# The causal mask of the row-maximum pass added by VectorE instead of TensorE, and the attention loops written out

## The chip, the cores and the metric

The kernel runs on one core of a Trainium2 chip. The time is that of one execution on the device, in microseconds (us); lower is better.

## The reference

The input is x, two sequences of 1,024 tokens with 256 features. Three sublayers follow each other: a mixture of experts (8 experts, 2 chosen for each token), causal attention (16 heads of 16 features, 4 key/value heads, rotary positions and a linear distance penalty per head), and the same mixture of experts again. Of the attention, this matters here:

```python
scores = jnp.einsum('bhqd,bhkd->bhqk', q, k) * scale
scores = scores + alibi[None]
causal = pos[None, :] > pos[:, None]
scores = jnp.where(causal[None, None], -jnp.inf, scores)
weights = jax.nn.softmax(scores, axis=-1)
out = jnp.einsum('bhqk,bhkd->bhqd', weights, v)
```

A key that lies ahead of its query takes no part. The softmax subtracts each row's maximum before the exponential.

## The kernel before

The program runs in the order expert layer a (`ffn`), `project` (queries, keys, values, split into bfloat16 parts), `attend`, `project_out`, expert layer b (`ffn`). Only `attend` and one load in `project` are touched.

`attend` works through 8 groups: 2 sequences times 4 key/value heads, each with its 4 query heads. For each group it makes two passes over the scores. The **row-maximum pass** takes 48 pieces (12 shapes of 128 to 512 key columns by 4 heads): TensorE multiplies a piece into one of 3 PSUM buffers `mscore` (line 1293). Where the piece ends on the diagonal, 32 times of 48, a second product of an identity and the constant `future` adds -1e30 above the diagonal of its last 128 columns (line 1297). VectorE reduces the piece to one negated maximum per row (line 1421). The maxima, as two bfloat16 numbers, are turned by TensorE (`turn_shifts`, line 1338), copied to `shiftT` (line 1446) and written by SyncE's DMA queue into two rows of the query operand `qt` (line 1234), so that the second pass's product subtracts them. The **exponential pass** takes 48 transposed pieces: TensorE multiplies into one of 2 PSUM buffers `score` (lines 1309 and, for its own mask, 1312), ScalarE takes the exponential into `probs` (line 1406), and after each four heads TensorE multiplies them with the values in float32 (`v_round`, line 1329). Four such pieces make a round; a group has 12 rounds, numbered 0 to 11 here.

TensorE does both passes in one instruction stream. The order is written out: after each exponential piece of group n, `maxima` yields the maximum pieces of group n + 1 (and the first 9 of n + 2) that are due, and VectorE follows the same list. Each engine takes its instructions in order, so TensorE at a maximum piece whose buffer isn't yet reduced also holds back the scores that ScalarE waits for. The 48 maximum pieces of group 0 run ahead of everything (the first pass below), with nothing beside them.

Groups 1 to 5 are one run-time loop on TensorE and on VectorE (`Fori`); ScalarE, GpSimd and SyncE have loops of their own. Groups 0, 6 and 7 are written out in TensorE's and VectorE's code. In a loop, the values that semaphores are waited for and the addresses hang on n and are worked out by register instructions between the others. Group 7 takes no maxima at all, and group 6 those of group 7 alone, in its rounds 0 to 9.

After group 0's shifts SyncE issues, in order: the loads of the second sequence's keys and queries, a reload of X (2 MB), the load of the output weights `wo` (line 1249), and only then group 1's shifts.

## Time and profile before

| | |
|---|---|
| Median of 3 runs | 1073.27 us (1070.84 to 1075.65) |
| Profiled execution, span | 1069.0 us |
| Expert layer a and `project` | 0 to 400.6 us |
| First pass (maxima of group 0) | 400.6 to 431.8 us, with the first shifts |
| Groups 0 to 7 (first exponential of each to the next) | 40.1, 37.9, 35.8, 35.8, 35.8, 35.7, 33.5, then to about 719 us |
| `project_out` and expert layer b | the rest |

For the profiled execution the page gives the span from the first to the last instruction and no device time of its own; the median of the runs is 4.3 us above that span. TensorE is PE, its weight loads PEld, VectorE DVE, ScalarE ACT and GpSimd POOL in the rows, and a q behind a name is that engine's queue of instructions. Matmuls and VectorE's instructions overlap their neighbours, so that a sum of durations is more than the time that they take; the time from one start to the next is what one costs.

### The profile page before, as it was taken

How to read it: one execution, taken by the hardware profiler on the slowest of the kernel's cores; microseconds unless marked ns; L12 is line 12 of the kernel's file. 1: busy time of each engine (PE TensorE's matmuls, PEld its weight loads, DVE VectorE, ACT ScalarE, POOL GpSimd, SP SyncE). 2: the span in 40 equal slices, each digit the busy share in tenths (PEclk: the TensorE clock that was granted, in tenths of full speed). 3: DMA queues.
4: the chain of work that ended last, by engine and by line, in shares of the span. 5: the costliest groups of instructions: out<-in, count | busy, mean ns of one | idle time of the engine just before them, and what ended most of it. 6: DMA issues, size and time to landing. Idle time of an engine off the chain costs nothing. (4 is left out here: it accounts for less than half of the span.)

```text
span 1069.0 us, 22853 instructions
## 1 busy us (share of the span) xinstructions
PE 923.4 (86%) x7726; PEld 724.2 (68%) x7726; DVE 641.3 (60%) x1736; ACT 493.5 (46%) x1123; POOL 236.3 (22%) x198
## 2 busy tenths in 40 slices
PE   6599999999983848979999999877879999999994
PEld 6489999999982632333444344326769999999994
DVE  6765566655424768757777777307765755567540
ACT  6144344543433430545656666663524454444540
POOL 0133343433420450000000000000014333443322
PEclk9999999999995875889999999998569999999997
DMA  9232454324417168950000000001804433544324
GB/s 330 98 92 49 116 128 117 86 62 118 89 21 208 38 148 110 124 115 2 0 1 1 0 0 1 1 1 26 299 26 124 118 79 68 123 123 118 78 26 104
DMA packets 60607, 90.04 MB, mean 84 GB/s; under 512 B 7793, under 2 KB 53105, under 8 KB 59953
## 3 DMA queue, kind: packets, MB, share of 16 engines
q1 hardware_dynamic: 45200, 68.43, 23.2%
q0 software_dynamic: 15360, 20.98, 11.6%
q8 instruction: 30, 0.49, 0.2%
q14 instruction: 17, 0.13, 0.0%
HBM read 67.90 MB, written 26.21 MB: 88 GB/s over the span
## 5 line engine op out<-in xcount | busy, mean ns | idle before, releaser
L1406 ACT ACTIVATE a_probs<-a_score 128x512 f32<-128x512 f32 (+3 forms) x384 | 174.1, 490 | 134.6 <-PE a_score L1312 102.1
L1421 DVE TENSOR_REDUCE a_piecemax<-a_mscore 128x1 f32<-128x512 f32 (+3 forms) x384 | 193.4, 551 | 64.1 <-PE a_mscore L1297 33.4
L1293 PE MATMUL a_mscore<-kt,qt 104*128 (+3 forms) x384 | 129.8, 357 | 19.6 <-SPq L1238 15.2
L1309 PE MATMUL a_score<-qt,kt 104*128 (+3 forms) x384 | 127.8, 339 | 16.8 <-ACT a_probs L1406 7.1
L702 DVE SCALAR_TENSOR_TENSOR hlo_a<-up_a,hhi_a 128x320 fp32r<-128x320 f32 x128 | 62.1, 490 | 85.5 <-ACT hhi_a L526 84.7
L702 DVE SCALAR_TENSOR_TENSOR hlo_b<-up_b,hhi_b 128x320 fp32r<-128x320 f32 x128 | 62.1, 490 | 85.3 <-ACT hhi_b L526 84.6
L1309 PEld LDWEIGHTS a_score<-qt,kt 104*128 (+1 forms) x384 | 37.1, 97 | 108.4 <-ACT a_probs L1406 54.6
L442 PE MATMUL down_a<-w2hi_a,hhi_a 128*128 128x256 f32 x320 | 92.2, 288 | 0.0
L442 PE MATMUL down_b<-w2hi_b,hhi_b 128*128 128x256 f32 x320 | 92.2, 288 | 0.0
L442 PE MATMUL down_b<-w2hi_b,hlo_b 128*128 128x256 f32 x320 | 90.5, 283 | 0.0
L442 PE MATMUL down_a<-w2hi_a,hlo_a 128*128 128x256 f32 x320 | 90.5, 283 | 0.0
L442 PE MATMUL down_a<-w2lo_a,hhi_a 128*128 128x256 f32 x320 | 90.5, 283 | 0.0
L442 PE MATMUL down_b<-w2lo_b,hhi_b 128*128 128x256 f32 x320 | 90.5, 283 | 0.0
L526 ACT ACTIVATE hhi_a<-up_a 128x320 fp32r<-128x320 f32 x128 | 56.0, 437 | 59.6 <-PE up_a L422 56.3
L526 ACT ACTIVATE hhi_b<-up_b 128x320 fp32r<-128x320 f32 x128 | 56.0, 437 | 59.5 <-PE up_b L422 55.7
L422 PE MATMUL up_a<-xthi_a,w1hi_a 128*128 128x320 f32 x256 | 82.2, 321 | 1.3 <-DVE xtlo_a L694 1.3
L422 PE MATMUL up_b<-xthi_b,w1hi_b 128*128 128x320 f32 x256 | 82.1, 321 | 1.3 <-DVE xtlo_b L694 1.3
L1329 PE MATMUL a_oT<-a_probs,a_vg 128*32 128x512 f32 (+3 forms) x768 | 82.7, 504 | 0.0
L303 POOL DMA_INDIRECT xe_b<-normalised,row_in_b x40 | 39.4, 985 | 188.3 <-DVE nrow_out_b L650 178.5
L314 POOL DMA_INDIRECT accumulated<-ysb_a,row_out_a x40 | 62.6, 1565 | 79.7 <-ACT ysb_a L535 74.8
L314 POOL DMA_INDIRECT accumulated<-ysb_b,row_out_b x40 | 62.7, 1568 | 79.0 <-ACT ysb_b L535 74.2
L422 PE MATMUL up_a<-xtlo_a,w1hi_a 128*128 128x320 f32 x256 | 80.2, 313 | 0.0
(266 smaller groups left out, 2216.0 us busy)
## 6 DMA issues: line engine op xcount, KB each, us to landing
w1raw_a<-in_L_ffn_w SPq DMA_DIRECT2D x8, 1024.0 KB, 6.5
w2raw_a<-in_L_ffn_w SPq DMA_DIRECT2D x8, 1024.0 KB, 5.7
w1raw_b<-in_L_ffn_w SPq DMA_DIRECT2D x8, 1024.0 KB, 6.8
w2raw_b<-in_L_ffn_w SPq DMA_DIRECT2D x8, 1024.0 KB, 5.6
q_parts<-p_parts SPq DMA_DIRECT2D x4, 768.0 KB, 3.9
qt<-q_parts SPq DMA_DIRECT2D x6, 512.0 KB, 19.9
qt<-q_parts SPq DMA_DIRECT2D x6, 384.0 KB, 14.9
X<-in_L_attn_x SPq DMA_DIRECT2D x4, 512.0 KB, 5.7
```

Of the source, the lines that this page charges most:

```text
L303: pool.indirect_dma_start(out=xe[:, r, :], out_offset=None, in_=xn_dram[:, :], in_offset=bass.IndirectOffsetOnAxis(ap=row_in[:, r:r + 1], ...
L314: pool.indirect_dma_start(out=acc[:, :], out_offset=bass.IndirectOffsetOnAxis(ap=row_out[:, r:r + 1], axis=0), in_=ysb[:, r, :], in_offset ...
L422: mm = pe.matmul(o, w[:, k, f * P:(f + 1) * P], x[:, a:a + HALFCAP], start=(n == 0), stop=(n == 3 * KD - 1))
L442: mm = pe.matmul(o, h[:, f, r * P:(r + 1) * P], w[:, f, :], start=(n == 0), stop=(n == 3 * KF - 1))
L526: act.activation(hhi[:, f, c * HALFCAP:(c + 1) * HALFCAP], up[i % 4][:, 0:HALFCAP], ACT.Relu).then_inc(hhi_ok, 1)
L702: dve.scalar_tensor_tensor(hlo[:, f, a:a + HALFCAP], up[i % 4][:, 0:HALFCAP], 0.0, hhi[:, f, a:a + HALFCAP].bitcast(F32), ALU.max, ALU.sub ...
L1293: mm = pe.matmul(mscore[m % NM][:, 0:w], qt[:, n * GROUP + hh, i * P:(i + 1) * P], kt[:, n, k0:k0 + w], start=True, stop=True)
L1309: mm = pe.matmul(score[s % NS][:, 0:w], kt[:, n, j * P:(j + 1) * P], qt[:, n * GROUP + hh, q0:q0 + w], start=True, stop=True)
L1329: mm = pe.matmul(oT[2 * HD * hh:2 * HD * (hh + 1), q0:q0 + w], vg[:, j, :], probs[t % 2][hh][:, 0:w], start=(j == 0), stop=(j == (BANK * ( ...
L1406: act.activation(probs[t % 2][hh][:, 0:w], score[s % NS][:, 0:w], ACT.Exp).then_inc(expd, 1)
L1421: dve.tensor_reduce(piecemax[:, hh, t:t + 1], mscore[m % NM][:, 0:MAX_PIECES[t][2]], AX.X, ALU.max, negate=True).then_inc(reduced, 1)
```

## The change

In the row-maximum pass the diagonal pieces no longer get a mask product on TensorE. VectorE adds a slice of a new float32 constant `ahead` (128 by 512, zeros and -1e30) and takes the maximum in one call, `tensor_tensor_reduce`, whose sum goes to a new buffer `masked` and whose maximum goes to `piecemax`. The other 16 pieces keep their reduction. The maxima are no longer negated there but in `finish_shifts`, whose four small instructions stay four. The exponential pass keeps its mask. All run-time loops of `attend` are written out for all engines. `ahead` is one more load of 256 KB in `project`'s queue.

```diff
         @block.tensor  (max_piece)
-                last = k0 + w == (i + 1) * P
...
                 mm = pe.matmul(mscore[m % NM][:, 0:w], qt[:, n * GROUP + hh, i * P:(i + 1) * P],
                                kt[:, n, k0:k0 + w], start=True, stop=True)
-                if last:
-
-                    mm = pe.matmul(mscore[m % NM][:, w - P:w], identb[:, :], future[:, :], start=False,
-                                   stop=True, skip_group_check=True)
                 mm.then_inc(mscored, 1)
...
         @block.vector  (reduce_piece)
-                dve.tensor_reduce(piecemax[:, hh, t:t + 1], mscore[m % NM][:, 0:MAX_PIECES[t][2]], AX.X,
-                                  ALU.max, negate=True).then_inc(reduced, 1)
+                i, k0, w = MAX_PIECES[t]
+                src, dst = mscore[m % NM][:, 0:w], piecemax[:, hh, t:t + 1]
+                if k0 + w == (i + 1) * P:
+                    dve.tensor_tensor_reduce(masked[:, m % NM, 0:w], src, ahead[:, BANK - w:BANK], 1.0, NEG, ALU.add,
+                                             ALU.max, dst).then_inc(reduced, 1)
+                else:
+                    dve.tensor_reduce(dst, src, AX.X, ALU.max).then_inc(reduced, 1)
...
         finish_shifts
-                                  ALU.min).then_inc(s_fin, 1)
+                                  ALU.max).then_inc(s_fin, 1)
...
-                dve.tensor_copy(shiftb[:, 0, :, :], shift[:, :, :]).then_inc(s_fin, 1)
+                dve.tensor_scalar(shiftb[:, 0, :, :], shift[:, :, :], -1.0, None, ALU.mult).then_inc(s_fin, 1)
...
-            with pe.Fori(1, GROUPS - 2) as n:
+            for n in range(1, GROUPS - 2):
                 group(n, 2, True)
...
-            with act.Fori(1, GROUPS) as n:
+            for n in range(1, GROUPS):
                 group(n, True)
...
-            with dve.Fori(1, GROUPS - 2) as n:
+            for n in range(1, GROUPS - 2):
                 group(n, 2, True)
...
         project, @block.sync
             sp.dma_start(future[:, :], consts["future"]).then_inc(s_load, 16)
+            sp.dma_start(ahead[:, :], consts["ahead"]).then_inc(s_load, 16)
...
         constants
+    c["ahead"] = np.where(np.arange(BANK)[None, :] - (BANK - P) > r[:, None], NEG, 0.0).astype(np.float32)
```

What the new code makes of VectorE's stream, at the start of the first pass, before the change:

```order
L1476 MEMSET a_shiftb 128x32
L1421 TENSOR_REDUCE a_piecemax<-a_mscore 128x1 [waits a_mscored,a_blank]
L1421 TENSOR_REDUCE a_piecemax<-a_mscore 128x1 [waits a_mscored] x47
L1430 COPY a_shift<-a_piecemax 128x4x4 [waits a_reduced]
L1431 TENSOR_TENSOR a_shift<-a_piecemax 128x4x4
L1436 CAST a_shiftb<-a_shift 128x32 [waits a_fin]
L1438 TENSOR_TENSOR a_shiftb<-a_shift,a_shiftb 128x32 [waits a_fin]
```

and after it (an ISA row that reads `a_mscore` and `a_ahead` is the addition with its running maximum, the ISA row behind it writes the maximum out):

```order
L1480 MEMSET a_shiftb 128x32
L1424 TENSOR_REDUCE a_piecemax<-a_mscore 128x1 [waits a_mscored,a_blank]
L1424 TENSOR_REDUCE a_piecemax<-a_mscore 128x1 [waits a_mscored] x3
L1421 ISA a_masked,a_piecemax<-a_mscore,a_ahead 128x128 [waits a_mscored]
L1421 ISA a_piecemax 128x1
L1421 ISA a_masked,a_piecemax<-a_mscore,a_ahead 128x128 [waits a_mscored]
L1421 ISA a_piecemax 128x1
L1421 ISA a_masked,a_piecemax<-a_mscore,a_ahead 128x128 [waits a_mscored]
```

The call is two instructions: 32 of a group's 48 reductions become a pair, so that 48 instructions become 80.

On TensorE, at the end of round 0 of a group in the loop, before the change (ISA and REGISTER_ALU rows are the register instructions; L1221 is the helper `wait`):

```order
L1309 ISA
L1309 MATMUL a_score<-qt,kt 128x512
L1312 MATMUL a_score<-a_identb,a_future 128x128
L1221 REGISTER_ALU
L1293 ISA
L1293 MATMUL a_mscore<-kt,qt 128x256
L1297 MATMUL a_mscore<-a_future,a_identb 128x128
L1327 ISA
L1329 MATMUL a_oT<-a_probs,a_vg 32x128 x4
```

and the same place of group 1 after it, from one piece earlier to the next round's first score:

```order
L1306 MATMUL a_score<-qt,kt 128x512
L1309 MATMUL a_score<-a_identb,a_future 128x128
L1294 MATMUL a_mscore<-kt,qt 128x512
L1306 MATMUL a_score<-qt,kt 128x512
L1309 MATMUL a_score<-a_identb,a_future 128x128
L1294 MATMUL a_mscore<-kt,qt 128x256
L1326 MATMUL a_oT<-a_probs,a_vg 32x128 x4
L1306 MATMUL a_score<-qt,kt 128x512
```

The register instructions are gone, and so is the mask product behind the 256-column maximum piece; the scores' own mask (L1309 after, L1312 before) stays.

## Rows read from the trace of the kernel before

**Rows 1.** Span and DMA rate, from the page (40 slices).

```profile
span 1069.0 us, 22853 instructions
...
GB/s 330 98 92 49 116 128 117 86 62 118 89 21 208 38 148 110 124 115 2 0 1 1 0 0 1 1 1 26 299 26 124 118 79 68 123 123 118 78 26 104
```

**Rows 2.** Attention by stretch (windows): busy us (instructions), clock, DMA share, GB/s.

```profile
509.70:545.50 35.80, 34.26 (x266) 14.62 (x266) 26.22 (x57) 22.78 (x50) 0.47 (x2) 1.00 0.00 0
...
652.80:686.20 33.40, 31.91 (x254) 13.06 (x251) 22.02 (x48) 22.23 (x50) 0.47 (x2) 1.00 0.01 1
686.20:721.00 34.80, 27.36 (x194) 8.46 (x192) 2.04 (x6) 22.37 (x51) 0.24 (x1) 0.95 0.00 1
```

**Rows 3.** Waits in four looped groups, 510 to 652 us: waiter, releaser, us, times, longest.

```profile
ACT a_probs L1406 <- PE a_score L1312: 35.3, 64, 1.6
PEld a_score L1309 <- issue: 26.2, 59, 0.8
```

**Rows 4.** Waits in group 6, 653 to 686 us.

```profile
PEld a_mscore L1293 <- DVE a_piecemax L1421: 0.5, 2, 0.3
...
PEld a_score L1309 <- issue: 0.4, 2, 0.2
```

**Rows 5.** VectorE's timeline in the first pass: start, length in us, instructions merged.

```profile
416.80 8.19 DVE L1421 TENSOR_REDUCE a_piecemax<-a_mscore 128x1 f32<-128x512 f32 x16 [0.24 <-PE a_mscore L1297]
```

**Rows 6.** VectorE by shape, 401 to 425 us.

```profile
L1421 DVE TENSOR_REDUCE a_piecemax<-a_mscore 128x1 f32<-128x512 f32 x24 | 14.7, 680 | 1.0 <-PE a_mscore L1293 0.6 <-PE a_mscore L1297 0.2
...
L1421 DVE TENSOR_REDUCE a_piecemax<-a_mscore 128x1 f32<-128x128 f32 x8 | 2.0, 285 | 0.2
```

**Rows 7.** VectorE's timeline in the projection: two other kinds of instruction.

```profile
332.27 0.38 DVE L45 BATCH_NORM_AGGREGATE p_mv<-p_stats 128x2 f32<-128x6 f32 x4
...
369.03 2.47 DVE L1066 TENSOR_TENSOR p_terms<-p_half,p_tables 128x512 f32<-128x512 f32 x4
```

**Rows 8.** ScalarE's timeline, looped group 3.

```profile
545.53 2.34 ACT L1406 ACTIVATE a_probs<-a_score 128x512 f32<-128x512 f32 x4 [0.84 <-PE a_score L1312]
...
572.14 0.87 ACT L1406 ACTIVATE a_probs<-a_score 128x384 f32<-128x384 f32 x2 [1.03 <-PE a_score L1312]
...
579.01 0.55 ACT L1406 ACTIVATE a_probs<-a_score 128x128 f32<-128x128 f32 x2 [0.86 <-PE a_score L1312]
```

**Rows 9.** ScalarE's timeline, written-out group 6 and the start of 7.

```profile
652.76 2.23 ACT L1406 ACTIVATE a_probs<-a_score 128x512 f32<-128x512 f32 x4 [0.75 <-PE a_score L1312]
...
675.47 2.24 ACT L1406 ACTIVATE a_probs<-a_score 128x512 f32<-128x512 f32 x4
678.74 1.85 ACT L1406 ACTIVATE a_probs<-a_score 128x384 f32<-128x384 f32 x4 [1.03 <-PE a_score L1312]
...
686.21 1.08 ACT L1406 ACTIVATE a_probs<-a_score 128x512 f32<-128x512 f32 x2 [0.89 <-PE a_score L1312]
```

**Rows 10.** ScalarE's timeline, group 7.

```profile
707.39 1.75 ACT L1406 ACTIVATE a_probs<-a_score 128x512 f32<-128x512 f32 x3
```

**Rows 11.** ScalarE's timeline, group 0 and the first exponential of group 1.

```profile
457.87 1.91 ACT L1406 ACTIVATE a_probs<-a_score 128x384 f32<-128x384 f32 x4 [0.95 <-PE a_score L1312]
...
464.05 1.28 ACT L1406 ACTIVATE a_probs<-a_score 128x128 f32<-128x128 f32 x4 [0.73 <-PE a_score L1312]
471.87 0.60 ACT L1406 ACTIVATE a_probs<-a_score 128x512 f32<-128x512 f32 x1 [6.54 <-PE a_score L1312]
```

**Rows 12.** TensorE's timeline, group 0: scores of 128 columns and their masks.

```profile
463.97 0.22 PE L1293 MATMUL a_mscore<-kt,qt 104*128 104x128 bf16 x1
464.02 0.22 PE L1297 MATMUL a_mscore<-a_future,a_identb 128*128 128x128 bf16 x1
```

**Rows 13.** SyncE's and TensorE's timelines between groups 0 and 1.

```profile
433.17 29.82 SPq L1249 DMA_DIRECT2D wo<-in_L_attn_Wo  x1
463.34 1.41 SPq L1234 DMA_DIRECT2D qt<-a_shiftT  x2
...
471.07 0.58 PE L1309 MATMUL a_score<-qt,kt 104*128 x1 [5.48 <-DMA qt<-a_shiftT]
```

More of the change, by code:

```diff
@@ L786, in project @@
         NW = V0 + NK
-        identf, identb, future = held
+        identf, identb, future, ahead = held
         tables = sb("p_tables", [P, 4, SEQ], F32)
@@ L902, in _ @@
                     sp.wait_ge(s_store[i][n], 16 * CHUNKS // 2)
-            sp.wait_ge(s_load, 16 * (4 + PARTS + sum(MEETS)))
+            sp.wait_ge(s_load, 16 * (5 + PARTS + sum(MEETS)))
         @block.gpsimd
@@ L1145, in sem @@
             return ctx.enter_context(nc.semaphore(name))
-        identf, identb, future = held
+        identf, identb, future, ahead = held
         vg = sb("a_vg", [P, QT_TILES, 2 * HD], F32)
@@ L1155, in attend @@
         shiftT = sb("a_shiftT", [SHIFT_ROWS * GROUP * QT_TILES, P], BF16)
+        masked = sb("a_masked", [P, NM, BANK], F32)
         osb = sb("a_osb", [P, 2 * BANK], F32)
@@ L1233, in shifts @@
                 for s in range(SHIFT_ROWS):
-                    sp.dma_start(qt[PROWS + s:PROWS + s + 1, bass.ds(n * GROUP, GROUP), :].rearrange(
+                    sp.dma_start(qt[PROWS + s:PROWS + s + 1, n * GROUP:(n + 1) * GROUP, :].rearrange(
                         "o h (i q) -> o (h i) q", q=P), shiftT[s * R:(s + 1) * R, :]).then_inc(shift_in, 16)
@@ L1249, in _ @@
                     sp.dma_start(wraw[:, :, :], Wo.rearrange("(k p) n -> p k n", p=P)).then_inc(x_in, 16)
-                with sp.Fori((b - 1) * KV_HEADS + 1, b * KV_HEADS - 1) as n:
+                for n in range((b - 1) * KV_HEADS + 1, b * KV_HEADS - 1):
                     shifts(n)
@@ L1257, in _ @@
                 shifts(b * KV_HEADS)
-            with sp.Fori((BATCH - 1) * KV_HEADS + 1, GROUPS) as n:
+            for n in range((BATCH - 1) * KV_HEADS + 1, GROUPS):
                 shifts(n)
@@ L1278, in _ @@
             set_v(0)
-            with pool.Fori(1, GROUPS) as n:
+            for n in range(1, GROUPS):
                 set_v(n)
@@ L1408, in _ @@
             group(0, False)
-            with act.Fori(1, GROUPS) as n:
+            for n in range(1, GROUPS):
                 group(n, True)
@@ L1431, in finish_shifts @@
                 dve.tensor_tensor(shift[:, :, H:QT_TILES], two[:, :, :, 0], two[:, :, :, 1],
-                                  ALU.min).then_inc(s_fin, 1)
+                                  ALU.max).then_inc(s_fin, 1)
                 dve.wait_ge(s_fin, 4 * n + 2)
                 wait(dve, misc_shift, n)
-                dve.tensor_copy(shiftb[:, 0, :, :], shift[:, :, :]).then_inc(s_fin, 1)
+                dve.tensor_scalar(shiftb[:, 0, :, :], shift[:, :, :], -1.0, None, ALU.mult).then_inc(s_fin, 1)
                 dve.wait_ge(s_fin, 4 * n + 3)
-                dve.tensor_tensor(shiftb[:, 1, :, :], shift[:, :, :], shiftb[:, 0, :, :],
-                                  ALU.subtract).then_inc(s_fin, 1)
+                dve.scalar_tensor_tensor(shiftb[:, 1, :, :].rearrange("p h i -> p (h i)"),
+                                         shift[:, :, :].rearrange("p h i -> p (h i)"), -1.0,
+                                         shiftb[:, 0, :, :].rearrange("p h i -> p (h i)"),
+                                         ALU.mult, ALU.subtract).then_inc(s_fin, 1)
                 dve.wait_ge(s_fin, 4 * n + 4)
@@ L1455, in write_out @@
                 dve.wait_ge(s_rsum, 2 * n + c + 1)
-                d = attended[:, c * H:(c + 1) * H, bass.ds(n * GROUP * HD, GROUP * HD)]
+                d = attended[:, c * H:(c + 1) * H, n * GROUP * HD:(n + 1) * GROUP * HD]
                 dve.tensor_tensor(d.rearrange("p i (h d) -> p i h d", h=GROUP), m[:, :, :, 0:HD],
@@ L1642, in program @@
                     mid.enter_context(nc.sbuf_tensor("a_identb", [P, P], BF16)),
-                    mid.enter_context(nc.sbuf_tensor("a_future", [P, P], BF16)))
+                    mid.enter_context(nc.sbuf_tensor("a_future", [P, P], BF16)),
+                    mid.enter_context(nc.sbuf_tensor("a_ahead", [P, BANK], F32)))
             q_dram = nc.dram_tensor("q_parts", [BATCH, PARTS, 2, HALF, HEADS, SEQ], BF16).ap()
```

## The prediction

> **What bounds the kernel now.** I read the stretches of attention first, since nothing else is changed but one load. A looped group takes 35.8 us; TensorE is busy in 34.3 of them, VectorE in 26.2, ScalarE in 22.8, and the granted clock is 1.00, the 2.4 GHz level [rows 2]. So no engine is full by its own work alone, and I went to the waits. In four looped groups ScalarE waited 35.3 us for scores, and TensorE's weight loads for scores started late by 26.2 us, 59 times, with nothing in the profile to wait for ("issue") [rows 3]. In the written-out group 6 that item is 0.4 us [rows 4]. These are the register instructions of the loop. The bound is a chain: ScalarE frees a score buffer, TensorE computes the next score, with maximum pieces in between, then the round's value products, then the next score. What TensorE does outside this chain costs nothing.
>
> Two places are bound otherwise. In the first pass VectorE runs without a gap: 16 reductions in 8.19 us [rows 5]. And group 1 starts late: SyncE's queue is stuck for 29.82 us in the issue of `wo`, then issues group 1's shifts at 463.34, and TensorE stands 5.48 us until they have landed [rows 13], though group 0's last round had begun at 464.05 [rows 11]. That backlog starts when the first pass is done; so it moves with the first pass, and group 0's own pace has 5.5 us of slack.
>
> **The loops written out.** I compare rounds of equal work. Rounds 0 to 8: 545.53 to 572.14, 26.6 us, in looped group 3 [rows 8], and 652.76 to 678.74, 26.0 us, in group 6 [rows 9]: 0.6 us. Rounds 9 and 10 of group 6 lack maxima, so I take those of group 0, which has them all: 457.87 to 464.05, 6.2 us [rows 11], against 572.14 to 579.01, 6.9 us [rows 8]: 0.7 us. Round 11 has no counterpart; I add nearly nothing. That is 1.35 us for each of five groups: **-6.8 us**. It is far less than the 6.5 us of "issue" per group (26.2 / 4), as most of that lies beside ScalarE's work. Neither row has a gap at the loop's seam: ScalarE's idle time before a group's first exponential is 0.84 us in the loop [rows 8] and 0.89 between groups 6 and 7, with no loop [rows 9].
>
> The Trainium skill (Runtime: NRT & Kernel Launch, Instruction fetch mechanics) says that a taken branch out of the fetched window forces a fetch of code before work goes on. By that rule writing the loops out would give back a stall at each of the five seams; by these two rows there is none to give back, and the sum has nothing for it.
>
> **The masks off TensorE.** Two products of 128 columns start 0.05 us apart [rows 12], so I take about 0.055 us for a mask; 32 of them are 1.8 us per group. How much lands? Group 7 has no maxima. Its rounds 0 to 7 take 686.21 to 707.39, 21.2 us [rows 9, 10], those of group 6 652.76 to 675.47, 22.7 us [rows 9]. Taking away 32 maximum pieces (pieces 9 to 40 of the list: 13,056 columns, 102 units of 128, and 21 masks: 123 x 0.055 = 6.8 us of TensorE) gave 1.5 us, 23%. So 1.8 us give 0.4 us. It counts in groups 1 to 5 and for three quarters in group 6: 5.75 x 0.4 = **-2.3 us**. Bounds: nothing, or all of it, 10 us.
>
> **The pair on VectorE.** No row shows the instruction with its accumulator. Its main part is nearest to the product of a PSUM and an SBUF tensor: four of 128x512 in 2.47 us [rows 7]; less one duration of 0.68, three starts take 1.79, 0.60 each. The reductions run at the same pace: the 16 of rows 5 have, by the list, 8 x 512, 4 x 256 and 4 x 384 = 6,656 columns; at 0.60 us per 512 with some 0.07 fixed, 1.04 ns per column, they come to 8.0 us, and 8.19 is shown with the last one's tail. So the main part costs nothing more. The second part writes one number per row. Nearest are four instructions on 6 numbers in 0.38 us [rows 7], 0.075 us apart. I take 0.075 (low bound 0). High bound: it waits until the first has fully ended, 0.08 (duration 0.68 against a pace of 0.60 [rows 6, 7]), and takes a whole short duration, 0.15 (0.38 - 3 x 0.075): 0.23 us.
>
> First pass: 32 x 0.075 = 2.4 us, on the path, as VectorE has no gap. The 128-column pieces lose 0.24 us waiting for a masked product [rows 5], which happens twice and goes in part with the mask; I take 0.5 off: **+1.9 us**, and by the backlog it shifts group 1 as a whole.
>
> The groups: VectorE's 26.2 us become 28.6 in about 34 us. Behind a late reduction queue TensorE's next maximum piece and the scores behind it; three buffers give the slack. Now this wait is 0.5 us in group 6 [rows 4]. Round 5 (3 x 128, 3 x 512 columns, all masked) is the tightest: 3 x 0.20 + 3 x 0.60 = 2.4 us of reductions, then 2.85, where a round has 35.8 / 12 = 3.0 on average. I add 0.1 us a group: **+0.5 us**.
>
> The small instructions of `finish_shifts` stay four. `ahead` is 0.26 MB in the projection's queue, where the DMA moves 208 GB/s in one slice and 38 in the next [rows 1]: 1.3 us if it were exposed, but idle DMA time covers it; I take 0.
>
> Sum: -6.8 - 2.3 + 1.9 + 0.5 = -6.7 us. The span of 1069.0 [rows 1] becomes 1062.3; with the 4.3 us by which the median stood above it, 1066.6 us.
>
> **Rivals.**
> *The pair is dear (0.23 us, 0.25).* First pass 7.4 - 0.5 = +6.9. VectorE then has 33.6 us in a group of about 34; rounds 1, 5 and 9 overflow the three buffers, about 1 us a group, +6. With -6.8 and -2.3: +3.8, 1077 us. The waits of TensorE for `a_piecemax` would grow to microseconds. For it: the second half depends on the first. Against: short instructions follow each other at 0.075.
>
> *VectorE streams the addition at half rate (0.12).* Then 10,240 masked columns per group cost another 1.03 ns each, 10.5 us: the first pass +12.4, and a looped group 26.2 + 2.4 + 10.5 = 39.1 us on VectorE instead of 35.8: 5 x 3.3 = 16.5. Group 0 stays inside its 40 us, group 6 with four fifths of the pieces inside its own. 1073 + 29 = 1102 us. This is the slower side; it decides as soon as VectorE has over 34 us a group, which is an extra of 0.25 us per masked piece. Against it stands the product at 0.60 us per 512 [rows 7].
>
> A rule of the Trainium skill speaks for it: Vector Engine (DVE) Microarchitecture Reference, Points that are easy to get wrong, says that the instruction shape with accumulator and two non-bf16 sources in SBUF runs at half throughput, since no read port is left for the accumulator. Here one source is in PSUM; by the rule's letter it doesn't strike, and no row of before can show it.
>
> *More is given back than I count (0.13).* The masks count in full, 5.75 x 1.8 = 10 us instead of 2.3: 1066.6 - 7.7 = 1059 us. For it: a mask stands directly ahead of a score or of the value products in most rounds. Against it: the 23% of groups 6 and 7.
>
> *TensorE's clock falls (0.05).* With fewer columns the granted clock could drop to its 1.2 GHz level inside the groups. It was 1.00 in group 6 and 0.95 in group 7, which has no maxima [rows 2]; so 10% fewer columns should not do it. One group at 0.5 for a quarter of its length costs about 2 us (group 1 after its stall took 37.9 against 35.8); in all five, +10 - 6.7: 1077 us.
>
> The forecast has 0.45.
>
> **How the numbers follow.** Changes within 0.5%, 5.4 us, are about what cannot be told from none, so faster means under 1067.9 and slower over 1078.6. The forecast's own range is 1062 to 1071, two thirds of it faster: 0.30; the third rival adds 0.13 and the cheaper end of the first 0.05: faster 0.48. Slower: 0.12 and a third of the first and the last: 0.22. The rest, 0.30, is the same. The range leaves out the half rate and little else: 1057 to 1080.
>
> **What would show it.** In the profile after: the short second instruction's spacing 0.075 us, the pair at 512 columns 0.67; first pass 1.9 us longer and the gap before group 1 still ended by the DMA; groups 2 to 5 at 34.1 us; "issue" gone from the waits for scores; TensorE's waits for `a_piecemax` under 1 us a group; group 7 as before. The prediction is wrong if VectorE's pair takes over 0.8 us at 512 columns, if the groups' length follows VectorE's busy time, or if the written-out code brings waits that no engine explains.

## The result and the profile after

The changed kernel takes **1055.22 us** (4 runs, 1054.71 to 1058.06) against 1072.05 us of the kernel before in the same series (4 runs, 1069.20 to 1075.65): a ratio of **0.9854, interval 0.9827 to 0.9881**. (The ratio and its interval are estimated apart from the medians, here and in the table below; the quotient of these two medians is 0.9843.) By the medians it is faster by 16.8 us, by the ratio by 15.7, where 6.7 were forecast, and it lies below the forecast's range, which began at 1057. The profiled execution took 1054.71 us, its span is 1052.9 us. From the page, the rows that answer to [rows 1]:

```profile
span 1052.9 us, 21015 instructions
```

The windows of the first pass, of group 2 (a looped group before), and of group 6; they answer to [rows 2]. Columns: busy us (instructions) of PE, PEld, DVE, ACT, POOL, then the granted clock, DMA share, GB/s.

```profile
402.30:433.60 31.30, 25.69 (x61) 6.37 (x62) 27.89 (x99) 1.21 (x1) 0.75 (x4) 0.50 0.94 122
508.90:541.80 32.90, 31.71 (x236) 12.13 (x234) 26.23 (x89) 22.53 (x50) 0.47 (x2) 1.00 0.01 1
640.40:672.50 32.10, 30.66 (x226) 11.23 (x224) 22.22 (x76) 22.09 (x50) 0.47 (x2) 1.00 0.01 2
```

A middle group now takes 32.9 us, not 35.8. VectorE's busy time in it is what it was, 26.2 us, although it has 89 instructions for 57. The waits from 509 to 640 us, against [rows 3], which run over 142 us:

```profile
PEld a_score L1306 <- ACT a_probs L1403: 43.7, 104, 0.8
...
PEld a_mscore L1294 <- DVE a_piecemax L1421: 3.3, 8, 0.4
```

The item "issue" of the scores' weight loads, 26.2 us and 59 times before, is gone. In its place TensorE waits for what the chain should make it wait for, ScalarE's release of a score buffer. VectorE's new pair, in the first pass (start, length):

```profile
413.52 0.68 DVE L1421 CUSTOM_DVE_ANT_0 a_masked<-a_mscore,a_ahead 128x512 f32<-128x512 f32 x1
414.13 0.08 DVE L1421 DVE_READ_ACCUMULATOR2_ANT a_piecemax<- 128x1 f32 x1
414.13 0.68 DVE L1421 CUSTOM_DVE_ANT_0 a_masked<-a_mscore,a_ahead 128x512 f32<-128x512 f32 x1
414.74 0.08 DVE L1421 DVE_READ_ACCUMULATOR2_ANT a_piecemax<- 128x1 f32 x1
414.74 2.48 DVE L1424 TENSOR_REDUCE a_piecemax<-a_mscore 128x1 f32<-128x512 f32 x4
```

From one pair to the next it is 0.61 us; the plain reductions behind follow each other in 0.60 ((417.14 - 414.74) / 4). The second instruction starts with the next one. By shape, over the first pass, against [rows 6] (columns: busy us, mean ns, idle before and its releaser):

```profile
L1424 DVE TENSOR_REDUCE a_piecemax<-a_mscore 128x1 f32<-128x512 f32 x16 | 9.9, 682 | 0.8 <-PE a_mscore L1294 0.8
L1421 DVE CUSTOM_DVE_ANT_0 a_masked<-a_mscore,a_ahead 128x512 f32<-128x512 f32 x8 | 5.0, 685 | 0.2 <-PE a_mscore L1294 0.2
```

The addition with its maximum lasts as long as the plain reduction of the same width, 685 against 682 ns; at 128 columns it is 286 against 285 [rows 6]. VectorE's run of reductions was 401.37 to 424.98 us before (23.6) and is 403.00 to 426.5 now (23.5).

ScalarE's timeline of group 3 and the first exponential of group 4, which answers to [rows 8]:

```profile
541.90 2.23 ACT L1403 ACTIVATE a_probs<-a_score 128x512 f32<-128x512 f32 x4 [0.67 <-PE a_score L1309]
...
566.74 1.91 ACT L1403 ACTIVATE a_probs<-a_score 128x384 f32<-128x384 f32 x4 [0.89 <-PE a_score L1309]
...
574.75 0.60 ACT L1403 ACTIVATE a_probs<-a_score 128x512 f32<-128x512 f32 x1 [0.67 <-PE a_score L1309]
```

Group 1 is still late. TensorE's first score of it, and SyncE's queue ahead of it, against [rows 13]:

```profile
473.05 0.61 PE L1306 MATMUL a_score<-qt,kt 104*128 104x512 bf16 x1 [6.93 <-DMA qt<-a_shiftT]
```

```profile
434.93 30.28 SPq L1251 DMA_DIRECT2D wo<-in_L_attn_Wo  x1
465.26 205.48 SPq L1236 DMA_DIRECT2D qt<-a_shiftT  x14
```

**Where the time came from.** The times from a group's first exponential to the next, groups 0 to 7, read from ScalarE's timeline (the last one to the last exponential's start):

| | 0 | 1 | 2 | 3 | 4 | 5 | 6 | 7 |
|---|---|---|---|---|---|---|---|---|
| before | 40.1 | 37.9 | 35.8 | 35.8 | 35.8 | 35.7 | 33.5 | 31.8 |
| after | 40.2 | 35.3 | 32.9 | 32.9 | 32.9 | 32.9 | 32.1 | 29.7 |

The span fell by 16.1 us, and groups 1 to 7 fell by 17.6. Ahead of them stands +1.6 us by which the first maximum product starts later (400.65 before, 402.28 after), +0.2 in the first pass and +0.1 in group 0; behind them some 0.4 us less.

### The profile page after: what moved, and what is told of

Read it like the earlier page. It is cut to its first block and busy times, and to the rows that moved or that the text cites. A ratio compares the mean times of both kernels' runs of the same rounds, so it can differ in the third digit from the quotient of the medians.

```text
span 1052.9 us, 21015 instructions
## 1 busy us (share of the span) xinstructions
PE 906.2 (86%) x7470; PEld 706.0 (67%) x7470; DVE 642.0 (61%) x1992; ACT 492.0 (47%) x1123; POOL 236.3 (22%) x198
## 5 line engine op out<-in xcount | busy, mean ns | idle before, releaser
L1294 PE MATMUL a_mscore<-kt,qt 104*128 104x512 bf16 (+3 forms) x384 | 127.6, 356 | 20.2 <-SPq L1240 15.3
L1306 PE MATMUL a_score<-qt,kt 104*128 104x512 bf16 (+3 forms) x384 | 126.6, 336 | 17.1 <-DMA qt<-a_shiftT 7.9
L1421 DVE CUSTOM_DVE_ANT_0 a_masked<-a_mscore,a_ahead 128x384 f32<-128x384 f32 (+3 forms) x256 | 113.5, 487 | 23.9 <-PE a_mscore L1294 21.5
L1306 PEld LDWEIGHTS a_score<-qt,kt 104*128 104x128 bf16 x384 | 36.9, 97 | 110.2 <-ACT a_probs L1403 93.8
L1424 DVE TENSOR_REDUCE a_piecemax<-a_mscore 128x1 f32<-128x512 f32 x128 | 83.5, 686 | 26.5 <-PE a_mscore L1294 22.5
```

The lines of the kernel that those rows point to most:

```text
L1294: mm = pe.matmul(mscore[m % NM][:, 0:w], qt[:, n * GROUP + hh, i * P:(i + 1) * P], kt[:, n, k0:k0 + w], start=True, stop=True)
L1306: mm = pe.matmul(score[s % NS][:, 0:w], kt[:, n, j * P:(j + 1) * P], qt[:, n * GROUP + hh, q0:q0 + w], start=True, stop=True)
L1421: dve.tensor_tensor_reduce(masked[:, m % NM, 0:w], src, ahead[:, BANK - w:BANK], 1.0, NEG, ALU.add, ALU.max, dst).then_inc(reduced, 1)
L1424: dve.tensor_reduce(dst, src, AX.X, ALU.max).then_inc(reduced, 1)
```

## The experiments

Two theories stood against each other behind the result. **A**: the written-out loops give about twice what the prediction counted, because the row that it compared with, group 6, was written out on TensorE and VectorE only, while ScalarE was still in its loop there and SyncE and GpSimd too. **B**: the loops give what was counted, and the masks count for several times the 0.4 us a group. The groups of an experiment are read off ScalarE's timeline as above, and "a normal group" is one whose shifts came in time. Each ratio is to the kernel before, run in the same series. The layers ahead of attention and behind it scatter between the traces by some 5 us each, so differences of medians of 2 or 3 us size no term; the groups do.

| experiment | median us | ratio, interval | normal group us |
|---|---|---|---|
| the change | 1055.22 | 0.9854, 0.9827 to 0.9881 | 32.86 |
| loops_out | 1057.34 | 0.9879, 0.9864 to 0.9893 | 33.48 |
| loops_pe_dve | 1060.71 | 0.9908, 0.9893 to 0.9924 | 34.16 |
| loops_pe | 1061.21 | 0.9911, 0.9893 to 0.9930 | 34.53 |
| loops_act | 1067.38 | 0.9966, 0.9952 to 0.9980 | 35.23 |
| mask_dveout | 1068.13 | 0.9984, 0.9973 to 0.9994 | 35.06 |
| both_masks | 1058.13 | 0.9864, 0.9842 to 0.9887 | 33.52 |
| pair_dear | 1057.29 | 0.9863, 0.9841 to 0.9884 | 32.87 |
| pair_wide | 1063.63 | 0.9934, 0.9915 to 0.9953 | 33.35 |
| ahead_late | 1057.96 | 0.9877, 0.9853 to 0.9902 | 32.86 |
| late_x | 1048.66 | 0.9782, 0.9762 to 0.9802 | 32.86 |
| late_x_shift3 | 1050.90 | 0.9803, 0.9781 to 0.9825 | 33.3 |
| late_x_max13 | 1056.69 | 0.9871, 0.9849 to 0.9894 | 34.1 |

### All loops written out, the masks left on TensorE (loops_out)

```diff
-            with pe.Fori(1, GROUPS - 2) as n:
+            for n in range(1, GROUPS - 2):
...
-            with act.Fori(1, GROUPS) as n:
+            for n in range(1, GROUPS):
...
-            with dve.Fori(1, GROUPS - 2) as n:
+            for n in range(1, GROUPS - 2):
...
-                with sp.Fori((b - 1) * KV_HEADS + 1, b * KV_HEADS - 1) as n:
+                for n in range((b - 1) * KV_HEADS + 1, b * KV_HEADS - 1):
...
-            with pool.Fori(1, GROUPS) as n:
+            for n in range(1, GROUPS):
```

> The kernel before with all of attention's loops written out; masks stay on TensorE, reductions as before. Theory A (the loops cost more than I counted, as the groups that I compared with were still looped on ScalarE): rounds 5 to 10 of a group become those of group 0 before (2.72, 2.31, 2.60, 3.19, 3.39, 2.78 us), a looped group falls from 35.8 to 33.2 to 33.8 us, groups 6 and 7 by 0.4 to 0.8 us; total 11 to 14 us faster, ratio 0.987 to 0.990. Theory B (the loops give the 6.8 us of the prediction and the masks give the rest): groups at 34.4 us, 6 to 8 us faster, ratio 0.993 to 0.994.

Measured: 1057.34 us against 1070.59, ratio 0.9879; the loops alone are worth 13.2 us of the 16.8. ScalarE's timeline of group 3 and the first exponential of group 4:

```profile
539.60 2.23 ACT L1406 ACTIVATE a_probs<-a_score 128x512 f32<-128x512 f32 x4 [0.67 <-PE a_score L1312]
...
564.96 1.91 ACT L1406 ACTIVATE a_probs<-a_score 128x384 f32<-128x384 f32 x4 [0.95 <-PE a_score L1312]
...
571.13 1.28 ACT L1406 ACTIVATE a_probs<-a_score 128x128 f32<-128x128 f32 x4 [0.73 <-PE a_score L1312]
573.09 1.09 ACT L1406 ACTIVATE a_probs<-a_score 128x512 f32<-128x512 f32 x2 [0.67 <-PE a_score L1312]
```

The group takes 33.49 us; before it took 35.77. The prediction's three stretches can be read again. Rounds 0 to 8: 539.60 to 564.96, 25.4 us, where [rows 8] had 26.6 and group 6 [rows 9] 26.0. Rounds 9 and 10: 6.2 us, as in group 0 and as counted. Round 11: 1.96 us, where it was 2.29 in the loop (the rows of group 3 before, 579.01 to the next group's start), and the prediction had counted nothing. So the two steps that were wrong are the 0.6 us (it is 1.2) and the nothing of round 11 (it is 0.3). This supports A.

The waits from 510 to 640 us:

```profile
PEld a_score L1309 <- ACT a_probs L1406: 34.1, 78, 0.8
...
PEld a_score L1309 <- issue: 1.4, 7, 0.2
```

The 26.2 us of "issue" [rows 3] go with the loops alone, down to 1.4; in `loops_pe`, below, the same stretch shows 1.4 as well, so that they go with TensorE's loop. Of the 9.2 us by which four groups get shorter, 5.0 go with that loop (35.77 to 34.53, below): a fifth of that wait was on the path.

### One engine at a time (loops_pe_dve, loops_pe, loops_act)

TensorE's and VectorE's loop written out, the others kept:

```diff
-            with pe.Fori(1, GROUPS - 2) as n:
+            for n in range(1, GROUPS - 2):
...
-                d = attended[:, c * H:(c + 1) * H, bass.ds(n * GROUP * HD, GROUP * HD)]
+                d = attended[:, c * H:(c + 1) * H, n * GROUP * HD:(n + 1) * GROUP * HD]
...
-            with dve.Fori(1, GROUPS - 2) as n:
+            for n in range(1, GROUPS - 2):
```

> Only TensorE's and VectorE's loops of the kernel before are written out; ScalarE, GpSimd and SyncE keep theirs. Theory A: what I measured on group 6 is this case, so a looped group falls to about 34.4 us, 6 to 8 us faster in all, and groups 6 and 7 stay at 33.4 and 31.8 us. Theory B expects the same here as with all loops written out, within 1 us.

ScalarE's loop alone:

```diff
-            with act.Fori(1, GROUPS) as n:
+            for n in range(1, GROUPS):
```

> Only ScalarE's loop of the kernel before is written out. Theory A: ScalarE's register instruction lies between the end of one exponential's wait and the next; without it group 6 falls from 33.4 to about 32.9 us and group 7 loses its long round 8 (4.40 us) or not; groups 1 to 5 gain 0 to 0.5 us each, since TensorE's own register instructions are still late there; total 1 to 4 us faster. Theory B: nothing, within 1 us.

TensorE's loop alone:

```diff
-            with pe.Fori(1, GROUPS - 2) as n:
+            for n in range(1, GROUPS - 2):
```

> The kernel before with TensorE's loop alone written out. If it is TensorE's register instructions that the groups wait for, nearly all of what TensorE's and VectorE's loops gave together (about 9.8 us of 13) comes with this one: groups 2 to 5 at 34.2 to 34.6 us, ratio 0.991 to 0.993. If VectorE's 40 ns ahead of each reduction matter too: rounds 9 and 10, where it hands over the shifts, stay at 3.6 to 3.8 and 2.8 to 3.1 us, ratio 0.993 to 0.995.

Measured, in normal groups: 35.77 us before, 34.53 with TensorE's loop out, 34.16 with VectorE's as well, 33.48 with all. The last step of 0.68 us is of ScalarE's, GpSimd's and SyncE's loops together; the latter two were not written out by themselves. ScalarE's loop alone gives 0.54 us in the looped groups, and, what decides between the theories, it shortens group 6 too, whose TensorE code was written out already. From `loops_act`'s ScalarE timeline, the first exponentials of groups 6 and 7:

```profile
650.35 0.60 ACT L1406 ACTIVATE a_probs<-a_score 128x512 f32<-128x512 f32 x1 [0.67 <-PE a_score L1312]
...
683.14 0.60 ACT L1406 ACTIVATE a_probs<-a_score 128x512 f32<-128x512 f32 x1 [0.87 <-PE a_score L1312]
```

That is 32.79 us; before, 33.45 [rows 9]. The 0.66 us come in equal small parts: where a round's first exponential has to wait for its score, it starts 0.07 to 0.08 us sooner. Round 4 and the next one of group 6, before and with ScalarE's loop written out:

```profile
664.98 1.59 ACT L1406 ACTIVATE a_probs<-a_score 128x256 f32<-128x256 f32 x4 [0.75 <-PE a_score L1312]
667.69 0.60 ACT L1406 ACTIVATE a_probs<-a_score 128x512 f32<-128x512 f32 x1 [1.13 <-PE a_score L1309]
```

```profile
662.25 1.59 ACT L1406 ACTIVATE a_probs<-a_score 128x256 f32<-128x256 f32 x4 [0.68 <-PE a_score L1312]
664.89 1.16 ACT L1406 ACTIVATE a_probs<-a_score 128x512 f32<-128x512 f32 x2 [1.05 <-PE a_score L1309]
```

In the loop ScalarE's wait has a value that a register instruction works out ahead of it; that it is this instruction that takes the 0.07 us, and nothing else of the loop, is argued, not shown. The step from round 4 to the next is 2.71 us in the first and 2.64 in the second.

VectorE's loop shows in round 10 alone. The starts of rounds 10 and 11 of group 3, `loops_pe` and then `loops_pe_dve` (the last row is group 4's first exponential):

```profile
570.74 0.69 ACT L1406 ACTIVATE a_probs<-a_score 128x256 f32<-128x256 f32 x2 [1.56 <-PE a_score L1312]
...
573.83 1.26 ACT L1406 ACTIVATE a_probs<-a_score 128x128 f32<-128x128 f32 x4 [0.81 <-PE a_score L1312]
```

```profile
570.32 0.69 ACT L1406 ACTIVATE a_probs<-a_score 128x256 f32<-128x256 f32 x2 [1.56 <-PE a_score L1312]
...
573.03 1.27 ACT L1406 ACTIVATE a_probs<-a_score 128x128 f32<-128x128 f32 x4 [0.81 <-PE a_score L1312]
576.41 1.08 ACT L1406 ACTIVATE a_probs<-a_score 128x512 f32<-128x512 f32 x2 [2.11 <-PE a_score L1312]
```

Round 10 is 3.09 us in the first and 2.71 in the second. The last row tells why the medians of the two hardly differ (0.9911 and 0.9908): in this group round 11 took 3.38 us instead of the 2.0 of a normal one, since the next group's shifts landed late. What one engine gained, the transfer took back in some groups. Theory B wanted this kernel within 1 us of `loops_out`; it is 3.4 us slower.

No seam of a loop shows a stall of its own. ScalarE's idle time before a group's first exponential is 0.84 us with the loops [rows 8], 0.75 with TensorE's written out, 0.67 with all. By the Trainium skill (Runtime: NRT & Kernel Launch, Instruction fetch mechanics), a taken branch out of the fetched window has to wait for a fetch of code; these rows leave 0.09 us for TensorE's branch and 0.08 for ScalarE's, and the latter is the same as at every other wait.

### The masks moved, the other loops kept (mask_dveout)

The edits of masks and maxima as in the change, and VectorE's loop written out; the loops of TensorE, ScalarE, GpSimd and SyncE stay. The pair wasn't tried within a run-time loop of VectorE.

```diff
         max_piece: no mask product on TensorE
-                if last:
-
-                    mm = pe.matmul(mscore[m % NM][:, w - P:w], identb[:, :], future[:, :], start=False,
...
         reduce_piece: the pair for the diagonal pieces
+                    dve.tensor_tensor_reduce(masked[:, m % NM, 0:w], src, ahead[:, BANK - w:BANK], 1.0, NEG, ALU.add,
...
-            with dve.Fori(1, GROUPS - 2) as n:
+            for n in range(1, GROUPS - 2):
```

> The masks are moved as in the change and VectorE's loop is written out, while TensorE, ScalarE, GpSimd and SyncE keep their loops. Theory A: the masks give 0.4 to 0.9 us a group, 2 to 5 us in all, as the wait for the register instructions stays. Theory B: the masks give 8 to 10 us, as each is on the path.

Measured: 0.9984, 1.7 us, with a normal group at 35.06 us (0.7 less than before, VectorE's part of it included). Of the waits from 510 to 640 us:

```profile
PEld a_score L1306 <- issue: 27.9, 62, 0.8
```

The same 130 us of the kernel before have 24.2 us of it: a part of the time that the masks leave free turns up as a longer wait for "issue". But not all. Rounds 0 to 8 of group 3, which VectorE's loop doesn't touch:

```profile
541.58 2.34 ACT L1403 ACTIVATE a_probs<-a_score 128x512 f32<-128x512 f32 x4 [0.84 <-PE a_score L1309]
...
567.66 0.87 ACT L1403 ACTIVATE a_probs<-a_score 128x384 f32<-128x384 f32 x2 [0.97 <-PE a_score L1309]
```

They take 26.1 us, where the kernel before takes 26.6 [rows 8]; with all loops written out the same rounds go from 25.4 (`loops_out`) to 24.8 (the change). The masks give 0.5 us in these rounds in either case, so here they are worth the same whether TensorE is looped or not. That the ratio makes only 1.7 us of it and the medians 2.5 doesn't tell against this: in this trace attention is 4.7 us shorter from the first exponential to the last (281.4 for 286.2), and the layers behind it are 2 us longer. B wants several times the 2.3 us counted for the masks, here too, where attention as a whole gains 4.7, VectorE's loop included; it falls.

### Both masks (both_masks)

The change, with TensorE's mask product put back in front of VectorE's pair, so that the maximum is masked twice:

```diff
+                last = k0 + w == (i + 1) * P
...
+                if last:
+                    mm = pe.matmul(mscore[m % NM][:, w - P:w], identb[:, :], future[:, :], start=False,
+                                   stop=True, skip_group_check=True)
                 mm.then_inc(mscored, 1)
```

> The changed kernel with TensorE's mask products put back beside VectorE's pair (the mask is then added twice). Theory C (the pair costs nothing that counts): groups 2 to 5 like those of the kernel with all loops written out and nothing else, 33.5 us, the first pass within 0.5 us of 23.6, ratio to before 0.987 to 0.989. Theory D (the pair costs about what the prediction took, 0.075 us each, and the masks' removal gives more than 0.4 us a group to make up for it): first pass 26 us, ratio 0.990 to 0.992.

Measured: 0.9864. ScalarE's rows at the start of group 2 and of group 3:

```profile
506.36 2.23 ACT L1408 ACTIVATE a_probs<-a_score 128x512 f32<-128x512 f32 x4 [0.67 <-PE a_score L1314]
...
539.88 1.09 ACT L1408 ACTIVATE a_probs<-a_score 128x512 f32<-128x512 f32 x2 [0.67 <-PE a_score L1314]
```

33.52 us. Against `loops_out` (33.48) that prices the pair: 0.04 us a group, nothing. Against the change (32.86) it prices the mask: 0.66 us a group, 35% of the 1.8 us that 32 mask products take. The medians can't tell this apart (their intervals overlap); normal groups, which repeat within 0.02 us, can, though `both_masks` has only this one. Theory C holds.

### A dearer pair (pair_dear, pair_wide)

```diff
+                    for _ in range(3):
+                        dve.memset(idle[:, idles[0]:idles[0] + 1], 0.0)
+                        idles[0] += 1
```

> The changed kernel with three one-column memsets into a spare tile behind each of the 256 pairs, which makes a pair dearer by about 3 x 0.07 = 0.2 us. It prices the prediction's rival, a dear pair, which was put at +3.8 us against before, 10.5 us above the forecast. If that price was right: first pass +6 to 7 us, groups 2 to 5 longer by 0.7 to 1.5 us, 10 to 13 us slower than the changed kernel, ratio to before 0.995 to 0.998. If VectorE has more slack in the groups than thought: only the first pass, +6 us, ratio 0.990 to 0.992.

A miss as an experiment: three memsets of one column were meant to add 0.2 us behind each pair, and added nearly nothing. VectorE's timeline:

```profile
406.53 0.42 DVE L1423 CUSTOM_DVE_ANT_0 a_masked<-a_mscore,a_ahead 128x256 f32<-128x256 f32 x1
406.54 0.07 DVE L1426 MEMSET a_idle<- 128x1 f32 x3
...
406.90 0.42 DVE L1423 CUSTOM_DVE_ANT_0 a_masked<-a_mscore,a_ahead 128x256 f32<-128x256 f32 x1
```

The pairs of 256 columns follow each other at 0.37 us, where `pair_wide` below shows 0.34 from a pair's start to what follows it. So a reduction of 144 columns was put in the memsets' place:

```diff
+                    dve.tensor_reduce(idle[:, idles[0]:idles[0] + 1], ahead[:, 0:144], AX.X, ALU.max)
+                    idles[0] += 1
```

> The changed kernel with an extra reduction of 144 columns from SBUF behind each of the 256 pairs, 0.2 us each at the pace of the other reductions. This makes VectorE's pair dear, as three one-column memsets did not (they took under 0.03 us in all). By the prediction's rival the first pass grows by 6 to 7 us and each of groups 1 to 5 by about 1 us: 11 to 13 us slower than the changed kernel, ratio to before 0.995 to 0.998. If the three buffers and the earlier order of the maxima hide it in the groups, only the first pass counts: 6 to 7 us slower, ratio 0.990 to 0.992.

```profile
428.08 0.41 DVE L1423 CUSTOM_DVE_ANT_0 a_masked<-a_mscore,a_ahead 128x256 f32<-128x256 f32 x1
428.42 0.08 DVE L1423 DVE_READ_ACCUMULATOR2_ANT a_piecemax<- 128x1 f32 x1
428.42 0.29 DVE L1425 TENSOR_REDUCE a_idle<-a_ahead 128x1 f32<-128x144 f32 x1
428.64 0.41 DVE L1423 CUSTOM_DVE_ANT_0 a_masked<-a_mscore,a_ahead 128x256 f32<-128x256 f32 x1
```

The addition costs 0.22 us from start to start, so this kernel has the "dear pair" of the first rival. It takes 1063.63 us, some 8.5 more than the change (0.0080 of 1071). The first pass's reductions take 29.4 us for 23.5: 5.9 us, near the rival's 6.9. A normal group takes 33.35 us: 0.5 more, where the rival had 1. The whole lies between the two expectations, as the groups pay half of what the rival said.

### `ahead` loaded later (ahead_late)

```diff
-            sp.dma_start(ahead[:, :], consts["ahead"]).then_inc(s_load, 16)
...
                     load_parts(sp, q_dram, k_dram, qt, kt, 0, 1, s_load)
+                    if c + 1 < CHUNKS:
+                        sp.dma_start(ahead[:, :], consts["ahead"]).then_inc(s_load, 16)
```

> The changed kernel with the load of the new constant moved in SyncE's queue from ahead of the stores of queries and keys to behind the first sequence's loads. If the load delayed the projection (attention's first product came 1.6 us later after the change), this takes 1 to 2 us off and the product comes at about 400.7 us. If that was scatter between executions: within 0.5 us, and the start of attention scatters by a microsecond over the runs.

Measured: 0.9877, and the first maximum product at 400.43 us:

```profile
400.43 0.61 PE L1295 MATMUL a_mscore<-kt,qt 104*128 104x512 bf16 x1 [17.05 <-SPq L1241]
```

That is 1.9 us earlier than in the change's trace, and yet no faster. Over all the traces here this start lies between 398.3 (`loops_pe`, without the load) and 403.5 us (`late_x_shift3`, with it), and also at 399.1 with the load in its place (`pair_dear`). The 1.6 us are within the scatter of the layers ahead. A cost of the load of up to a microsecond would be hidden in it.

### The loads of X and `wo` behind group 1's shifts (late_x), and two more schedules

```diff
-                if b == 1:
-
-                    sp.dma_start(X[:, :, :], x_dram.rearrange("(t p) d -> p t d", p=P)).then_inc(x_in, 16)
-
-                    sp.dma_start(wraw[:, :, :], Wo.rearrange("(k p) n -> p k n", p=P)).then_inc(x_in, 16)
                 for n in range((b - 1) * KV_HEADS + 1, b * KV_HEADS - 1):
                     shifts(n)
+                    if n == 1:
+                        sp.dma_start(X[:, :, :], x_dram.rearrange("(t p) d -> p t d", p=P)).then_inc(x_in, 16)
+                        sp.dma_start(wraw[:, :, :], Wo.rearrange("(k p) n -> p k n", p=P)).then_inc(x_in, 16)
```

> The changed kernel with the reload of X and the load of the output weights moved in SyncE's queue from ahead of group 1's shifts to behind them. TensorE stood 7.9 us before group 1 for those shifts. Theory E (the backlog of these 2.3 MB sets group 1's start): the wait falls under 1 us, group 0 takes 33 to 34 us instead of 40.2, 6 to 8 us faster than the changed kernel, ratio to before 0.978 to 0.980. Rival (the loads of the second sequence's keys and queries ahead of it are enough to delay the shifts): less than 2 us.

Measured: **1048.66 us** (5 runs, 1047.28 to 1050.13), ratio 0.9782: the fastest kernel of this study. SyncE's queue issues the shifts at once, and the two loads behind them in 1 and 2 us instead of 30:

```profile
461.69 1.14 SPq L1236 DMA_DIRECT2D qt<-a_shiftT  x2
462.87 0.94 SPq L1250 DMA_DIRECT2D X<-accumulated  x1
463.86 2.10 SPq L1251 DMA_DIRECT2D wo<-in_L_attn_Wo  x1
```

```profile
464.74 0.39 PE L1304 MATMUL a_score<-qt,kt 104*128 104x512 bf16 x1 [0.27 <-DMA qt<-a_shiftT]
```

TensorE waits 0.27 us for group 1's shifts, not 6.93 (the 7.9 in the expectation is ScalarE's wait for the score), and group 0 takes 34.0 us instead of 40.2. The medians differ by 6.6 us (1055.22 and 1048.66).

The long issue of `wo` is the smaller part of this. In the change group 1's shifts were ready for SyncE at 463.30 us and issued from 465.26:

```profile
463.10 0.20 DVE L1450 COPY a_shiftT<-a_misc 64x128 bf16<-64x128 bf16 x1
```

```profile
DMA to landing us min/median/max: 6.3/6.6/7.0
```

That is 2 us late; then they took up to 7.0 us to land, at 473.0, behind the 2.3 MB of X and `wo`, which landed at 471.0 and 472.7. In `late_x`, issued ahead of that traffic:

```profile
DMA to landing us min/median/max: 2.1/2.3/2.5
```

So 2 us were the issue and 4.5 the landing. Something else goes with the wait. In the change the granted clock falls to 0.50 at 469.8 us, while TensorE stands idle, and stays there for 6.8 us, so that group 1's round 0 takes 3.92 us instead of 2.61; `late_x` has no such dip there, and its round 0 takes 2.61. Against this `late_x` has a dip in group 7 that the change's trace lacks, 1.3 us. At the end of group 1 both kernels wait for group 2's shifts, for 1.8 us in `late_x` and 1.5 in the change.

Two schedules tried to give the shifts more time, one step earlier, and with the maxima begun two steps earlier as well:

```diff
-        SHIFT_STEP = MAX_STEP + 4
+        SHIFT_STEP = MAX_STEP + 3
```

> The changed kernel with X and the output weights loaded behind group 1's shifts, and the shifts turned and copied one piece earlier (step 40 instead of 41). The last round of some groups took 2.9 to 3.4 us instead of 1.9, with TensorE waiting for the shifts' DMA. If the copy's time sets that, it falls by about 0.4 us in those groups, 0 to 2 us in all, ratio to before 0.976 to 0.978. If TensorE at the earlier step waits for VectorE instead, round 10 grows by as much and nothing is gained.

```diff
-        MAX_STEP = STEPS - 11
-        SHIFT_STEP = MAX_STEP + 4
+        MAX_STEP = STEPS - 13
+        SHIFT_STEP = MAX_STEP + 5
```

> As the kernel with X loaded late, but all maximum pieces of a group come two exponential pieces earlier and the shifts are turned at step 40. If the shifts' landing is the wait at the groups' ends, they land earlier and the wait goes: ratio to before 0.975 to 0.978. If the maxima then fall where they stand ahead of scores, the rounds grow by more than the wait: ratio 0.979 to 0.985.

Neither helps: 1050.90 and 1056.69 us. With the shifts one step earlier round 10 grows from 2.69 to 3.12 us:

```profile
531.69 0.39 ACT L1401 ACTIVATE a_probs<-a_score 128x256 f32<-128x256 f32 x1 [1.48 <-PE a_score L1307]
...
534.81 0.51 ACT L1401 ACTIVATE a_probs<-a_score 128x128 f32<-128x128 f32 x2 [0.68 <-PE a_score L1307]
```

TensorE then stands 0.64 us at the turn of the shifts, within a round that has no slack, and the scores stand behind it:

```profile
532.51 0.22 PE L1333 MATMUL a_misc<-a_identb,a_shiftb 128*128 128x128 bf16 x1 [0.64 <-DVE attended L1459]
```

With the maxima earlier a normal group takes 34.1 us instead of 32.9. Why the shifts land late in single groups and in others not is open: from issue to landing they take 1.7 us at least and 1.9 in the median in the change's trace, but 3.2 in group 2, with next to no other traffic (the 7.0 are group 1's).

## Why the prediction was wrong, step by step

**The bound.** Right. It named the chain from the release of a score buffer over TensorE's score to ScalarE, with the register instructions in it. With the loops gone the wait for "issue" goes, and TensorE waits for ScalarE.

**The loops written out: the step that failed.** "That is 1.35 us for each of five groups: -6.8 us." It measured 2.29 us for each looped group (35.77 to 33.48), plus 0.66 in group 6 (`loops_act`) and 0.68 in group 7 (30.41 us in `loops_pe`, 29.73 in `loops_act`), whose parts were not in the sum at all: 12.8 us together, and 13.2 by the medians of `loops_out`. The comparison of rounds was sound in form, but group 6 wasn't free of loops. The kernel's text, quoted ahead, says that ScalarE has a loop of its own, from group 1 to 7; the prediction treated "written out" as a property of the group, where it is one of an engine in a group. The missing half lies in two places that `loops_out` shows: 0.6 us more in rounds 0 to 8, which `loops_act` shows as ScalarE's 0.08 us at each waited exponential, and 0.3 us in round 11, which had been set to nothing for want of a counterpart. Group 6's round 11, 2.0 us, would have come near, although it has no maximum pieces: `loops_pe_dve` takes 2.0 us in a normal round 11 that has them.

**The masks off TensorE.** The mechanism was right, the size too low by a third: 0.62 us a group with the pair (`loops_out` to the change) and 0.66 without (`both_masks` to the change), 35% of 1.8 us, for the 0.4 (23%) of the sum. The 23% was read off the comparison of groups 6 and 7. That ScalarE was in its loop there isn't the reason, as the masks give the same with the loops and without in rounds 0 to 8 (`mask_dveout`); whole maximum pieces stand at other places than masks, which may be it, but no run here shows why the share differs. The traces' normal groups make 5.75 x 0.64 = 3.7 us of it for the forecast's 2.3; the medians of `loops_out` and the change, 0.9879 and 0.9854, have 2.7 for masks, pair and `ahead` together, within intervals as wide as that. To that extent the two terms are independent, as the sum took them.

**The pair on VectorE.** The main part was right: it runs at the reductions' pace, 0.60 us per 512 columns. The second part was forecast at 0.075 us and takes 0.01 (0.61 against 0.60). The +1.9 us of the first pass did not come (-0.1), nor the +0.5 us in the groups (0.04 a group). Its spacing was put down from four 6-number instructions of another kind [rows 7], within bounds of 0 and 0.23 us; the low one was right. The 0.5 us taken off for masked products hardly came either: the first pass's reductions took 23.6 us before and take 23.5.

**The rivals.** The dear pair is excluded by the spacing, and `pair_wide` shows what it would have cost: 8.5 us above a pair that costs nothing more, rather than the rival's 6.9 + 6 = 12.9. Half rate is excluded by the same row. The rule of the Trainium skill (Vector Engine (DVE) Microarchitecture Reference, Points that are easy to get wrong) is on two sources in SBUF, neither in bfloat16; with one of them in PSUM, as here, 512 columns take 0.61 us, and the case of the rule isn't run here. TensorE's clock stayed at 1.00 in groups 2 to 7, with 10% fewer columns; in group 1 it was 0.94 before and is 0.96. In the first pass it was 0.55 and is 0.50, and the pass, bound by VectorE, takes as long as before. "More is given back" was the right direction at the wrong place: it put 7.7 us on the masks, and the loops had them.

**What would show it.** The gap before group 1 is still ended by the DMA, and grew from 5.48 to 6.93 us: the backlog is tied to the first pass (the `wo` issue begins at 434.93, 1.8 us later than before), and group 0's rounds 0 to 10 got 1.3 us shorter, which the wait took up. Groups 2 to 5 take 32.9 us, not 34.1. TensorE's waits for `a_piecemax` are 3.3 us in four groups, 0.8 a group, under 1 as said. Group 7 isn't as before: 29.7 against 31.8 us. Of that, some 0.7 go with ScalarE's loop, and 1.4 are a dip of the clock that the trace of before had and this one hasn't. A window of before, whose clock is 0.50:

```profile
708.50:711.50 3.00, 2.96 (x14) 0.60 (x14) 0.00 (x0) 1.20 (x3) 0.00 (x0) 0.50 0.00 0
```

**The sum.** Of the 10.1 us by which the change of the time was missed (16.8 for 6.7), the loops are 6.4 (13.2 for 6.8), and masks, pair and first pass 2.8 (-2.7 for +0.1); 0.9 is within the scatter. The time itself was missed by 11.4, as the forecast started from a median of 1073.27, and the kernel before has 1072.05 in the whole series.

## What to carry to other kernels

When a written-out stretch is the yardstick for a loop, check for every engine of the chain that it is written out there; a term read off a half-free stretch is a lower bound, and a piece without a counterpart isn't zero. The time that register instructions cost lies in the waits that they stand behind, so their share in the list of waits (here 26.2 us in four groups) is an upper bound and the length of a unit of work the measure (5.0 of them). Where large loads stand ahead of a small transfer that the next stage needs, look there first, and at the landing as well as the issue: moving two loads behind two small ones gave 6.6 us, more than the masks.

## What the hardware showed that was not expected

- VectorE's read of its accumulator costs 0.01 us from start to start, though it lasts 0.08, and three one-column memsets behind it cost 0.02 to 0.03 us together (`pair_dear`). Very short instructions of another kind stood 0.075 us apart [rows 7].
- ScalarE's loop costs 0.07 to 0.08 us each time that a round's first exponential waits for its score (`loops_act`).
- The issue of `wo` takes 30 us on SyncE where it stands directly behind the loads of keys, queries and X, and 2.1 us where it stands behind X alone and the keys and queries have landed (`late_x`). Small transfers issued behind both land after 6.3 to 7.0 us instead of 1.9.
- The granted clock dips to 0.50 for 3.4 to 6.8 us in group 7 of the kernel before, and in group 7 of five experiments' traces (`loops_out` and `late_x` among them), in different rounds; the change's trace has that dip only behind attention. In the idle stretch before group 1 a dip of 6.8 us or more begins in every trace with that wait; the three `late_x` traces, without the wait, have none.
